# Conv2 by the minimal filter F(2,3) along the width, reciprocals spread by DMA, the leaky function as a maximum

**Trace summary.** The page is one execution under the profiler, slowest core; times in us unless marked ns, Lnnn a source line. Parts: engine busy times, 40 slices in busy tenths (PEclk is TensorE's granted clock), DMA queues, the critical chain, the costliest instruction groups (busy, mean ns, idle before and its releaser), DMA issues.

```text
span 1851.7 us, 60316 instructions
## 1 busy us (share of the span) xinstructions
PE 1800.6 (97%) x25654; PEld 1429.6 (77%) x25654; DVE 1374.7 (74%) x3196; ACT 1034.7 (56%) x2219; POOL 815.4 (44%) x676
## 2 busy tenths in 40 slices
PE   5699999999999999999999999999999999999997
PEld 2478787878787878787877877787878787878776
DVE  5777777777777777777777777777777777777762
ACT  3556565656565656565656565656555555555551
POOL 1334444444444444444444444444444444444442
PEclk7899999999999999999999999999999999999999
DMA  3033434343434343434343434343434343434333
GB/s 96 14 99 87 106 87 107 87 106 87 107 87 106 87 106 87 106 87 106 87 107 88 105 87 106 88 105 87 106 89 105 88 105 89 105 89 105 87 100 100
DMA packets 105778, 175.14 MB, mean 95 GB/s; under 512 B 61763, under 2 KB 62214, under 8 KB 105382
## 3 DMA queue, kind: packets, MB, share of 16 engines
q1 hardware_dynamic: 105510, 171.29, 36.9%
HBM read 31.51 MB, written 28.31 MB: 32 GB/s over the span
## 4 chain that ended last, share of the span: by engine, by line
PE 94%; DVE 2%; DMA 1%; SPq 1%; ACT 1%; issue 0%; POOL 0%; POOLq 0%; DVEq 0%; ACTq 0%
PE psum L1161 39%; PE psum L976 8%; PE psum L933 6%; PE psum L1106 4%; PE psum L1059 4%; PE psum L1108 4%; PE psum L1107 4%; PE psum L1018 3%; PE psum L921 3%; PE psum L1072 3%; PE psum L906 2%; PE psum L993 2%; PE psum L1088 2%; PE psum L1089 2%; PE psum L1099 2%; PE psum L1046 1%
## 5 line engine op out<-in xcount | busy, mean ns | idle before, releaser
L1161 PE MATMUL psum<-y_a,w_a 128*96 128x384 f32 x1728 | 370.1, 350 | 3.2 <-DMA y_c<-y_low 2.8
L1161 PE MATMUL psum<-y_b,w_b 128*96 128x384 f32 x1728 | 339.6, 340 | 0.0
L823 POOL TENSOR_TENSOR rstd<-var_eps,neg_half 128x6 f32<-128x6 f32 x96 | 127.6, 1329 | 440.7 <-DVE var_eps L615 440.7
L674 DVE RECIPROCAL r_sum<-psum 128x384 f32<-128x384 f32 x96 | 245.5, 2557 | 87.7 <-PE psum L1059 87.7
L863 POOL TENSOR_TENSOR y_low<-y,y_a 96x784 f32<-96x784 f32 x96 | 150.7, 1570 | 362.6 <-ACT y_a L536 362.6
L1161 PEld LDWEIGHTS psum<-y_b,w_b 128*96 128x96 f32 x1728 | 279.4, 162 | 29.0
L1161 PEld LDWEIGHTS psum<-y_a,w_a 128*96 128x96 f32 x1728 | 265.6, 162 | 42.9 <-issue 3.8
L527 ACT ACTIVATE positive<-psum 96x384 f32<-96x384 f32 x192 | 93.6, 487 | 357.2 <-PE psum L1161 357.2
L876 POOL TENSOR_TENSOR x<-x,positive 96x384 f32<-96x384 f32 x192 | 191.2, 996 | 195.5 <-DVE x L756 195.5
L492 ACT ACTIVATE e_sb<-psum 128x768 f32<-128x768 f32 x192 | 145.2, 808 | 169.8 <-PE psum L1046 169.8
L756 DVE SCALAR_TENSOR_TENSOR x<-psum,x 96x384 f32<-96x384 f32 x192 | 105.7, 550 | 152.4 <-ACT positive L527 152.4
(11 more groups left out here) (110 smaller groups left out, 3844.1 us busy)
## 6 DMA issues: line engine op xcount, KB each, us to landing
y_b<-y_a SPq DMA_DIRECT2D x96, 367.5 KB, 4.8
x_in<-in_x SPq DMA_DIRECT2D x96, 288.0 KB, 3.7
out<-x SPq DMA_DIRECT2D x96, 288.0 KB, 2.5
y_a<-y_low SPq DMA_DIRECT2D x96, 122.5 KB, 4.8
y_b<-y_low SPq DMA_DIRECT2D x96, 122.5 KB, 4.3
y_c<-y_low SPq DMA_DIRECT2D x96, 122.5 KB, 4.0
y_c<-y_low SPq DMA_DIRECT2D x96, 122.4 KB, 3.7
y_c<-y_low SPq DMA_DIRECT2D x96, 122.2 KB, 3.6
```

The source lines that it names most:

```text
L674: nc.vector.reciprocal(r_sum[:, :], bank(BK_SUM, slice(0, 128), slice(0, HALF))).then_inc(r_sum_done, 1)
L1161: mm = nc.tensor.matmul(bank(BK_CONV2[j], slice(0, C), slice(0, HALF)), weights, rhs, start=(m == 0), stop=(m == 2 * TAPS + 2))
```

**Timings so far.**

| | before |
|---|---|
| time, median of 3 runs | 1857.21 us (1854.83 to 1858.17) |
| profiled execution, its own time | 1853.54 us |
| its span in the trace | 1851.7 us |
| granted TensorE clock, mean of the span | 0.989 |
| TensorE matmul busy | 1800.6 us (97%), 25654 instructions |
| TensorE weight load busy | 1429.6 us (77%) |
| VectorE busy | 1374.7 us (74%) |
| ScalarE busy | 1034.7 us (56%) |
| GpSimd busy | 815.4 us (44%) |
| DMA, share of 16 engines | 36.9%, 171.29 MB |
| DMA y_b<-y_a, issue to landing | 4.8 us for 367.5 KB |

**Task.**

```python
xw = x.reshape(B, Cc, nh, WS, nw, WS).transpose(0, 2, 4, 3, 5, 1).reshape(-1, N, Cc)
xn = (xw - mu) / jnp.sqrt(var + EPS) * ln_w
q, k, v = heads of (xn @ qkv_w.T + qkv_b)
attn = softmax(q @ k.T / sqrt(QD) + bias)
x = x + (attn @ v) @ proj_w.T + proj_b          # back in image order
a, b = split(conv1x1(x, cw1) + cb1)
y = a * sigmoid(b)
yp = jnp.pad(y, ((0, 0), (0, 0), (1, 1), (1, 1)), mode='edge')
y = conv3x3(yp, cw2) + cb2
y = jnp.where(y >= 0, y, 0.1 * y)
return x + y
```

**Modification.** Conv2 is computed by F(2,3) along the width: of each row of 98 columns four planes of 48 are made (`v`, 192 columns a row: two differences on VectorE, a sum and a difference on GpSimd), split, halo-filled and stacked like `y` before; the 3 taps of a row of the filter become 4 plane weights, made once at the start. Each plane takes 7 matmuls of 384 columns into a bank of its own; ScalarE copies one plane out and adds the bias, and VectorE combines the four into even and odd columns. The leaky function is `max(0.1 * o, o)` on VectorE, and GpSimd adds it to the residual in one operation. The matrix of ones is cut by blocks, so that the sums of the 6 blocks of a head lie on 6 of 16 partitions, in 64 columns; VectorE takes the reciprocal of 128 x 64, one DMA stores it to DRAM and a second reads it back spread over 16 partitions. Banks, distances (`BEHIND`) and the engines' orders are new. `y_a` had 4 slots, `v_a` has 3.

```diff
+PLANES = 4
+HALFW = W // 2
+VW = PLANES * HALFW
...
-    win_ones = (p[:, None] // N == np.arange(2 * QD)[None] // QD).astype(np.float32)
+    w, c = np.arange(2 * QD) // QD, np.arange(2 * QD) % QD
+    of_block = (c == np.arange(NB)[:, None]) | ((c >= NB) & (np.arange(NB)[:, None] == 0))
+    sum_cols = ((p[:, None, None] // N == w) & of_block[None]).astype(np.float32).reshape(128, NB * 2 * QD)
...
-            ldx=0, T1=1, bn=0, aggr=0, var=0, rstd=1, shift=1, norm0=0, T2_0=2, xnh0=0, xnl0=1, norm1=0,
-            T2_1=2, xnh1=0, xnl1=1, QKh=3, QKl=3, V=3, qh=1, kh=1, ql=2, kl=2, khead=2, qheadh=1, qheadl=3,
-            vh=1, Sb0=3, St0=3, max0=2, STb0=3, STt0=4, exp0=1, Sb1=3, St1=3, max1=2, STb1=4, STt1=4, exp1=1,
-            MT=3, mc=1, mx=2, STd=4, SUM=4, PV=4, recip=3, on=3, oh=3, ol=3, projh=4, projl=4, x2=3, x2h=2,
-            x2l=4, C1b_0=4, C1a_0=5, gate0=2, y0=3, C1b_1=4, C1a_1=4, gate1=2, y1=3, side=4, ya=3, ylow=4,
-            halh=3, hall=3, stk=5, cv0=7, cv1=7, cv2=7, cv3=7, cv4=7, cv5=7, relu0=5, leaky0=6, add0=7,
-            relu1=5, leaky1=6, add1=7, st=6)
-        LONGEST = 7
+            ldx=0, T1=2, bn=3, aggr=3, var=3, rstd=1, shift=1, norm0=1, T2_0=3, xnh0=1, xnl0=3, norm1=1,
+            T2_1=3, xnh1=1, xnl1=4, QKh=3, QKl=3, V=4, qh=2, kh=2, ql=4, kl=4, khead=4, qheadh=2, qheadl=2,
+            vh=2, Sb0=4, St0=4, max0=4, STb0=4, STt0=4, exp0=3, Sb1=4, St1=4, max1=4, STb1=4, STt1=4, exp1=3,
+            MT=4, mc=2, mx=2, STd=4, SUM=5, PV=5, recip=5, rk=2, rs=3, on=6, oh=6, ol=6, projh=5, projl=6,
+            x2=6, x2h=4, x2l=4, C1b_0=6, C1a_0=6, gate0=5, y0=7, C1b_1=6, C1a_1=6, gate1=5, y1=7, side=7,
+            tA=7, tB=5, ya=5, ylow=5, halh=5, hall=5, stk=6, cv0=9, cv1=9, cv2=9, cv3=9, m1=7, u=9, oe=9, w=9,
+            oo=9, lr=9, add=8, st=7)
+        LONGEST = 9
...
+                    sp.dma_start(flat(v_c, k, slice(GROUP * n, GROUP * n + GROUP))[:, 0:size - VW * n],
+                                 flat(v_low, k, slice(2 * GROUP, C), VW * n)).then_inc(stacked[i], 16)
+            def keep_reciprocals(turn, phase):
+                s = strip(turn, phase, BEHIND["rk"])
+                if not there(s):
+                    return
+                sp.wait_ge(r_sum_done, s + 1)
+                if s >= PAIR:
+                    sp.wait_ge(o_n_done, s - PAIR + 1)
+                sp.dma_start(kept[s % PAIR], r_part[:, :]).then_inc(r_kept[s % PAIR], 16)
+            def spread_reciprocals(turn, phase):
+                s = strip(turn, phase, BEHIND["rs"])
+                if not there(s):
+                    return
+                sp.wait_ge(r_kept[s % PAIR], 16 * (s // PAIR + 1))
+                if s > 0:
+                    sp.wait_ge(o_n_done, s)
+                rows = kept[s % PAIR].rearrange("(g z) q -> g (z q)", z=QD)[:, 0:NB * N]
+                sp.dma_start(r_sum[:, :, :], rows.unsqueeze(1).broadcast_to([8, QD, NB * N])).then_inc(r_sum_spread, 16)
...
+                halos_of_v_a(turn, phase)
                 load_x(turn, phase)
+                halos_of_v_low(turn, phase)
+                spread_reciprocals(turn, phase)
+                spread_maximum(turn, phase)
                 stack(turn, phase)
-                spread_maximum(turn, phase)
                 store(turn, phase)
-                halos_of_y_a(turn, phase)
-                halos_of_y_low(turn, phase)
+                keep_reciprocals(turn, phase)
...
-            def positive_part(turn, phase, j):
-                s = strip(turn, phase, BEHIND[f"relu{j}"])
-                if not there(s):
-                    return
-                if j == 0:
-                    after(act, add_done[0], s - 1)
-                    after(act, conv2_done[0], s)
-                if j == 1:
-                    after(act, add_done[1], s - 1)
-                    after(act, conv2_done[1], s)
-                nc.scalar.activation(positive[:, HALF * j:HALF * j + HALF], bank(BK_CONV2[j], slice(0, C), slice(0, HALF)),
-                                     ACT.Relu, scale=0.9).then_inc(positive_done[j], 1)
-            def y_high(turn, phase):
+            def plane1_out(turn, phase):
+                s = strip(turn, phase, BEHIND["m1"])
+                if not there(s):
+                    return
+                after(act, conv2_done[0], s)
+                after(act, odd_part_done, s - 1)
+                nc.scalar.activation(m1[:, :], bank(BK_CONV2[0], slice(0, C), slice(0, HALF)), ACT.Identity,
+                                     bias=c2_b[:, 0:1]).then_inc(m1_done, 1)
+            def v_high(turn, phase):
                 s = strip(turn, phase, BEHIND["ya"])
                 if not there(s):
                     return
-                after(act, y_side_done, s)
-                nc.scalar.activation(y_a[0:C, slot(phase, BEHIND["ya"]), 1:ROWS + 1, :], y[:, :, :],
-                                     ACT.Copy).then_inc(y_h_done, 1)
+                after(act, v_outer_done, s)
+                after(act, v_inner_done, s)
+                nc.scalar.activation(v_a[0:C, s % Y_SLOTS, 1:ROWS + 1, :], v[:, :, :], ACT.Copy).then_inc(v_h_done, 1)
...
-                nc.vector.reciprocal(r_sum[:, :], bank(BK_SUM, slice(0, 128), slice(0, HALF))).then_inc(r_sum_done, 1)
+                if s > 0:
+                    dve.wait_ge(r_kept[(s - 1) % PAIR], 16 * ((s - 1) // PAIR + 1))
+                nc.vector.reciprocal(r_part[:, :], bank(BK_SUM, slice(0, 128), slice(0, N))).then_inc(r_sum_done, 1)
...
-                nc.vector.tensor_tensor(o_n[:, :], bank(BK_PV, slice(0, 128), slice(0, HALF)), r_sum[:, :],
+                dve.wait_ge(r_sum_spread, 16 * (s + 1))
+                nc.vector.tensor_tensor(o_n[:, :], bank(BK_PV, slice(0, 128), slice(0, HALF)),
+                                        r_sum[:, :, :].rearrange("p b q -> p (b q)"),
...
-            def slope(turn, phase, j):
-                s = strip(turn, phase, BEHIND[f"leaky{j}"])
-                if not there(s):
-                    return
-                if j == 0:
-                    after(dve, positive_done[0], s)
-                if j == 1:
-                    after(dve, positive_done[1], s)
-                cols, x2_s = slice(HALF * j, HALF * j + HALF), x2[slot(phase, BEHIND[f"leaky{j}"])]
-                nc.vector.scalar_tensor_tensor(x2_s[:, cols], bank(BK_CONV2[j], slice(0, C), slice(0, HALF)), 0.1, x2_s[:, cols],
-                                               ALU.mult, ALU.add).then_inc(slope_done[j], 1)
+            def of_plane(t, k):
+                return t[:, :, :].rearrange("p i (k t) -> p i k t", k=PLANES)[:, :, k]
+            def outer_planes(turn, phase):
+                s = strip(turn, phase, BEHIND["tA"])
+                if not there(s):
+                    return
+                after(dve, y_side_done, s)
+                nc.vector.tensor_tensor(of_plane(v, slice(0, PLANES, 3)),
+                                        y[:, :, 0:W].rearrange("p i (t e) -> p i e t", e=2),
+                                        y[:, :, 2:W + 2].rearrange("p i (t e) -> p i e t", e=2),
+                                        ALU.subtract).then_inc(v_outer_done, 1)
+            def conv2_bank(piece):
+                return bank(BK_CONV2[piece], slice(0, C), slice(0, HALF))
+            def column(e):
+                return o2[:, :].rearrange("p (n e) -> p e n", e=2)[:, e]
+            def even_part(turn, phase):
+                s = strip(turn, phase, BEHIND["u"])
+                if not there(s):
+                    return
+                after(dve, conv2_done[1], s)
+                after(dve, m1_done, s)
+                after(dve, leaky_done, s - 1)
+                nc.vector.tensor_tensor(column(0), conv2_bank(1), m1[:, :], ALU.add).then_inc(even_part_done, 1)
+            def even(turn, phase):
+                s = strip(turn, phase, BEHIND["oe"])
+                if not there(s):
+                    return
+                after(dve, even_part_done, s)
+                nc.vector.tensor_tensor(column(0), conv2_bank(2), column(0), ALU.add).then_inc(even_done, 1)
+            def odd_part(turn, phase):
+                s = strip(turn, phase, BEHIND["w"])
+                if not there(s):
+                    return
+                after(dve, leaky_done, s - 1)
+                nc.vector.tensor_tensor(column(1), m1[:, :], conv2_bank(2), ALU.subtract).then_inc(odd_part_done, 1)
+            def odd(turn, phase):
+                s = strip(turn, phase, BEHIND["oo"])
+                if not there(s):
+                    return
+                after(dve, conv2_done[3], s)
+                after(dve, odd_part_done, s)
+                nc.vector.tensor_tensor(column(1), column(1), conv2_bank(3), ALU.subtract).then_inc(odd_done, 1)
+            def leaky_relu(turn, phase):
+                s = strip(turn, phase, BEHIND["lr"])
+                if not there(s):
+                    return
+                after(dve, add_done, s - 1)
```

(221 more changed lines are left out.)

189 lines of the change are left out of this document (87 added, 102 removed).

**Forecast.** TensorE (15.5 us a strip), VectorE (15.3) and a 20 us chain, not fully meshing, were taken to give 16.4 us a strip: 1857 - 154 + 10 = 1713, rounded down to 1700 us, range 1635 to 1775.

**After the run.** New time over old: 1.1726, so slower.

The changed kernel takes 2179.31 us (median of 4 runs, 2171.41 to 2181.82), the kernel before 1857.69 us in the same session. The ratio is 1.1726 with a 95% interval of 1.1712 to 1.1741: it is slower by 17%, or 321.6 us, 3.35 us on each of the 96 strips. The profiled execution spans 2178.3 us.

The account below looks back on a forecast made before the run.

Parts of the forecast that it names:

- Conv2 gets a third fewer matmuls, 2.5 us a strip: Conv2 on TensorE: 28 matmuls of 384 columns instead of 42, 14 x 0.178 = 2.5 us off each strip, all on the path.
- The pace before: Steady part of the kernel before: 17 strips pass in 306 us, 18.0 us each, with TensorE setting the pace.
- VectorE would need 15.3 us a strip: VectorE: from 14.3 us a strip, less reciprocal and slopes, plus a difference, four sums and a maximum, about 15.3 us.
- GpSimd about 12 us, low part about 3.1 us: GpSimd: low part grows from 784 to 1536 elements, 1.57 to about 3.1 us; with two operations more, about 12 us a strip.
- DMA share 65%: Transfers: the stacked tiles double in bytes, so the DMA share goes from 37% to perhaps 65%.
- A chain of some 20 us from Conv1 to Conv2 has one and a half strips to run in, so 16.4 us a strip: Conv1 through planes, high and low part, halos, stacking to Conv2: won't mesh fully with two engines near 15.5 us; 16.4 taken.
- the meshing: Fit of TensorE and VectorE, both near 15.5 us, with the 20 us chain: not full, so 16.4 us a strip.
- The strongest way to slower: stretched VectorE work beside GpSimd, or doubled DMA that holds Conv2 back, near 1950 us: Strided reads and GpSimd sharing stretch VectorE, or doubled DMA delays Conv2, to 19 us a strip, near 1950 us; slower 0.04.

**Why the prediction was wrong.**

**Outcome.** Forecast were 1700 us in a range of 1635 to 1775; measured were 2179.3 us, slower than before and not faster.

**The main cause.** The changed kernel isn't paced by an engine but by a loop of waits that turns once per strip. SyncE issues the spreading of the softmax's maximum, the six stack transfers and the store in 7.8 us; the store lands after 4.9 us; the residual on VectorE waits for it, as its tile has four slots; then come `k_head` (k laid out by heads) on VectorE, the scores and two planes of Conv2 on TensorE, and the maximum that SyncE waits for. Where nothing disturbs it, this loop turns in 18.3 us, no faster than the strips of the kernel before passed (18.5 us each): with a third slot for the low part of the planes the loop is still the chain, a strip takes 18.8 us in the mean, and the kernel 1911.8 us. That is why nothing was gained. The larger part of the loss, another 267.5 us or 2.8 us a strip, comes on top. With two slots the low part waits for stacking, and then runs just when `k_head` starts, which is held until GpSimd has finished: 2.20 instead of 0.63 us between 900 and 1300 us, 1.6 us a strip. That the hold costs time is shown by one added wait that keeps the two apart: `k_head` fell to 545 ns and the kernel to 2045.5 us. The other 1.2 us is put down by remainder to TensorE's clock, granted at 0.90 against 0.99 in that stretch. The chain of waits fits: scores and planes take 5.3 us a strip in it against 3.9 us with the third slot, and the same scores and planes that take 3.5 us at 2.4 GHz took 6.3 us at 1.2 GHz in a turn where TensorE had idled longer. No run changed the clock alone. The 2.5 us a strip that TensorE was relieved of brought nothing: its busy time even rose, from 1800.6 to 1813.0 us, and 365 us of the span it idled.

**Step by step.**

- *Conv2 gets a third fewer matmuls, 2.5 us a strip.* Right as work: 2688 matmuls instead of 4032, and seven of them take 1.22 us at the full clock, 0.174 us each (in the chain of the kernel with a fifth slot for the residual and a third for the low part). But the saving was counted as lying on the path; TensorE fell from 94% to 29% of the chain. The pace before was misread too, 18.0 us for 17 strips in 306 us: from the first `k_head` in that stretch to the last, 868.65 to 1164.68 us, it is 16 strips and 18.5 us each. So TensorE would need 16.0 us a strip and not 15.5. The forecast of the time takes a difference and is not moved by this. In the kernel with both slots, at clock 1.00, TensorE was busy 91% of 18.4 us, 16.7 us.
- *VectorE would need 15.3 us a strip.* Measured were 1533.1 / 96 = 16.0 us. The new operations were sized well (0.96 us for the difference, 0.54 to 0.56 for the sums that read PSUM, 0.95 for the maximum, 0.56 for the reciprocal). What was missed is `k_head`, taken over at its old 0.55 us although GpSimd's low part had doubled and could come to lie on it: 1.5 us a strip. Without that it would be 14.4 us, so the sum was 0.9 us too high; two old operations got shorter, the cast to `o_h` (827 to 354 ns) and the copy at the edges of `y` (931 to 183 ns), while a small one got longer (161 to 736 ns). In the timeline of before, around 1010 and 1016 us, both ran beside operations of GpSimd; that GpSimd held them too was not tested. VectorE's work was never the limit, 70% busy.
- *GpSimd about 12 us, low part about 3.1 us.* Measured 12.6 and 3.46 us.
- *DMA share 65%.* Measured 51.4%, in a longer span; the same transfer time would be 66% of 1700 us, so the size was right. Bandwidth wasn't what cost the time: with five and three slots the share was 64% between 900 and 1300 us and the time 1891.7 us. But the doubled bytes did count: with the stack cut to half its columns the kernel took 1950.5 us, 229 us less.
- *A chain of some 20 us from Conv1 to Conv2 has one and a half strips to run in, so 16.4 us a strip.* This is the step that failed. It priced one chain, and as something that either fits or not, and the 0.9 us over TensorE's 15.5 that it allowed for the meshing came from no row. Measured were 21.6 us a strip. The buffers close it to loops that must turn once per strip: with two slots for the low part, stacking, low part, halos and issues turned in 17.8 us (with `k_head` ahead of the residual, where this loop was the chain), and with four slots for the residual the other loop turned in 18.3 us at best. Neither fits into 16.4 us. The chain in which the SyncE list puts the store behind six stack issues wasn't priced.
- *The strongest way to slower: stretched VectorE work beside GpSimd, or doubled DMA that holds Conv2 back, near 1950 us.* Both happened in part, together and coupled: sharing with GpSimd stretched one operation, none was stretched by its strides, and the DMA held back the residual and the low part more than Conv2 (131.7 and 160.3 us of waiting against 82.8). The direction was named, but at 1950 us it was 229 us short, and slower got a chance of 0.04.

**What the runs settle, and what they don't.** Each single edit of a slot, an order or a wait took back 42% to 83% of the loss without less work: `k_head` ahead of the residual 1919.8 us, a fifth slot for the residual's tile 1993.3 us, a third slot for the low part 1911.8 us, a wait that keeps `k_head` and the low part apart 2045.5 us. The gains don't add: fifth and third slot together give 1891.7 us, and `k_head` first on top of these 2006.9 us, as it then takes 3.0 us. The hold is shown by the wait alone, which brings `k_head` to 545 ns. That it can't simply be waited away is shown too: with both slots and this wait the kernel takes 1950.2 us, since Conv1 then waits behind GpSimd's late low part. None of these kernels got under the 1857 us of before. With the third slot there, the fifth one, which opens the loop of the store, took off only 20 us more, little over the 17 us by which runs of one kernel differ, so another limit lies right behind it. What still holds the best of them at 1891.7 us, 18.6 us a strip with TensorE 70% and VectorE 19% of the chain, is only partly known: `k_head` with 2.2 us between 900 and 1300 us is in it. No run put the store ahead of the stack in SyncE's list, and whether another order of the engines gets under 18.5 us a strip is open.

**What to carry to other kernels.**

When a change takes work from the engine that sets the pace, write down every loop that the buffers close, with the DMA issues in the order in which one engine gives them out, and compare its turn with the new pace: here loops of 17.8 and 18.3 us left nothing of a saving of 2.5 us from a strip of 18.5 us. Look for operations of VectorE that run beside long GpSimd ones; their length in the old trace holds only for the old neighbours. A slot or one swap in an engine's list is a cheap first trial, but such gains don't add.

**What the runs showed of the hardware.**

A 0.55 us operation of VectorE with two operands in SBUF (`k_head`, 128 x 768 in 16 bit) that starts while GpSimd's low part, which reads SBUF too, is running ends 0.40 to 0.43 us after GpSimd's end, whatever is left of that. This holds for all 97 long `k_head` between 900 and 1300 us in the changed kernel and six of its variants; three of them took 2.24, 2.48 and 3.52 us. It takes 0.55 us where nothing of GpSimd ran beside it, and where it started first: in the kernel with `k_head` ahead of the residual one started at 1020.48, the low part at 1020.75, and then the low part took 3.62 instead of 3.46 us. The trace records the waiting as length of the operation, and shows no idle time ahead of it. The Trainium skill, "SBUF — State Buffer", section "SBUF: two separate sides", states that the port pair shared by the two is an exclusive lock, that the one that starts first holds it for its whole instruction, and that the other fully blocks; these traces agree, with the numbers just given.

The price of issuing a DMA was not constant either: between 900 and 1300 us the third transfer of the stack (240 KB) took SyncE 2.20 to 2.43 us in 16 of 18 turns, and with half of the columns 0.58 to 0.81 us, in the same place of the same list. In the other two turns it took 1.68 and 0.77 us, and the transfer issued just ahead of it, otherwise 0.59 to 0.82 us, took 1.47 and 1.84 us.
